# Order of the loads of replicated features in SyncE's queue: chunk by chunk

## What was changed

The queue of SyncE issues all three loads of `m_rep` of a chunk together. Load 2 of chunk 2 moves from behind ("m", 3, 1) to behind ("m", 2, 1), and load 2 of chunk 3 from behind ("m", 4, 1) to behind ("m", 3, 1).

```diff
-LOADS = [("store", 0, 0), ("w2", 0, 0), ("m", 0, 0), ("m", 0, 1), ("store", 1, 0), ("m", 0, 2), ("m", 0, 3), ("m", 1, 0), ("m", 1, 1), ("store", 2, 0),
-         ("x", 2, 0), ("m", 2, 0), ("m", 2, 1), ("store", 3, 0), ("x", 3, 0), ("m", 3, 0), ("m", 3, 1), ("m", 2, 2),
-         ("store", 4, 0), ("x", 4, 0), ("m", 4, 0), ("m", 4, 1), ("m", 3, 2), ("m", 4, 2),
-         ("copies", 0, 6)]
+LOADS = [("store", 0, 0), ("w2", 0, 0), ("m", 0, 0), ("m", 0, 1), ("store", 1, 0), ("m", 0, 2), ("m", 0, 3), ("m", 1, 0), ("m", 1, 1)]
+for _c in range(BY_SQUARES, NC):
+    LOADS += [("store", _c, 0), ("x", _c, 0), ("m", _c, 0), ("m", _c, 1), ("m", _c, 2)]
+LOADS += [("copies", 0, 6)]
```

## The program it belongs to

```python
x0 = e                                    # (1024, 32, 16): the looked-up rows
xk = x0
for W in (W0, W1, W2):                    # 64 outputs each
    xk = relu(einsum('bmd,bhd,mhk->bkd', x0, xk, W))
    outs.append(sum(xk, axis=2))
h = relu(concat(outs, dense) @ W_top1 + b_top1)
y = relu(h @ W_top2 + b_top2) @ W_top3
```

## The kernel as it stood

| | |
|---|---|
| median of 3 runs | 128.86 us (128.71 to 129.97) |
| profiled execution, its own time | 127.76 us |
| its span on the slowest core (5) | 126.0 us |
| spans of cores 0 to 3 | 121.3, 116.6, 121.4, 116.5 us |
| spans of cores 4 to 7 | 123.5, 126.0, 120.3, 125.1 us |
| busy on core 5: TensorE, VectorE, GpSimd, ScalarE | 97.3, 76.2, 73.5, 18.3 us |

### One profiled run, no edit

The page is one execution under the profiler, slowest core; times in us unless marked ns, Lnnn a source line. Parts: engine busy times, 40 slices in busy tenths (PEclk is TensorE's granted clock), DMA queues, the critical chain, the costliest instruction groups (busy, mean ns, idle before and its releaser), DMA issues.

```text
span 126.0 us, 2111 instructions; the slowest of 8 cores (116.5 to 126.0 us)
## 1 busy us (share of the span) xinstructions
PE 97.3 (77%) x812; PEld 65.8 (52%) x812; DVE 76.2 (60%) x100; ACT 18.3 (15%) x46; POOL 73.5 (58%) x59
## 2 busy tenths in 40 slices
PE   4861939995939960007994999988995899999993
PEld 4861738884919750005962566543551133256691
DVE  2031028749790597001999999908949999992111
ACT  0401602400000120001100100304031303020111
POOL 0178627373835888720691000999949979999100
PEclk9999985999996899855599999999999999999999
DMA  2892575670389515997269981287923300000000
GB/s 60 202 297 53 129 233 146 110 285 5 51 156 290 153 17 100 274 257 234 63 174 271 279 310 54 45 200 174 360 78 79 87 0 0 3 16 0 0 0 0
DMA packets 10184, 16.52 MB, mean 131 GB/s; under 512 B 2459, under 2 KB 7085, under 8 KB 10174
## 3 DMA queue, kind: packets, MB, share of 16 engines
q1 hardware_dynamic: 4814, 11.34, 30.4%
q10 hardware_dynamic: 4336, 4.79, 14.3%
q0 software_dynamic: 1024, 0.26, 3.8%
HBM read 12.94 MB, written 0.52 MB: 107 GB/s over the span
## 4 chain that ended last, share of the span: by engine, by line
PE 29%; DMA 25%; POOL 14%; another core or an unknown queue 12%; issue 10%; DVE 3%; ACT 3%; SPq 1%; DVEq 0%; ACTq 0%; POOLq 0%
PE slot_acc L614 16%; DMA m_rep<-x_scratch 9%; POOL gath L332 9%; DMA gath<-in_tables,rows_sb 5%; DMA early_sb<-in_early 5%; POOL prod_pool L348 5%; DMA rep_sb<-state 4%; DVE prod L392 3%; PE rep L669 2%; PE rep L560 2%; DMA x_scratch<-gath 2%; PE rep L688 1%; PE rep L604 1%; ACT state L475 1%
## 5 line engine op out<-in xcount | busy, mean ns | idle before, releaser
L392 DVE TENSOR_TENSOR prod<-m_rep,rep 128x1024 f32<-128x1024 f32 (+1 forms) x61 | 55.4, 970 | 19.5 <-PE rep L604 10.9
L614 PE MATMUL slot_acc<-prod,w_sb 128*64 128x128 f32 (+2 forms) x464 | 51.0, 362 | 5.1 <-issue 3.3
L348 POOL TENSOR_TENSOR prod_pool<-m_rep,rep_sb 128x512 f32<-128x512 f32 (+1 forms) x23 | 41.6, 1843 | 21.1 <-DMA rep_sb<-state 20.4
L332 POOL DMA_INDIRECT gath<-in_tables,rows_sb x32 | 31.7, 992 | 22.1 <-ACT state L475 9.6
L614 PEld LDWEIGHTS slot_acc<-prod,w_sb 128*64 128x64 f32 x464 | 31.8, 149 | 21.6 <-issue 8.4
L614 PE MATMUL slot_acc<-prod_pool,w_sb 128*64 128x256 f32 (+1 forms) x112 | 17.8, 429 | 0.9 <-POOL prod_pool L348 0.9
L604 PE MATMUL rep<-state,early_sb 128*128 128x128 f32 (+1 forms) x32 | 7.3, 379 | 11.8 <-ACT state L475 11.8
L392 DVE TENSOR_TENSOR layer_prod<-m_rep,x_rep 128x1024 f32<-128x1024 f32 (+1 forms) x6 | 12.2, 2060 | 4.3 <-DMA m_rep<-x_scratch 4.3
L614 PEld LDWEIGHTS slot_acc<-prod_pool,w_sb 128*64 128x64 f32 x112 | 7.6, 137 | 8.9 <-POOL prod_pool L348 3.7
L604 PEld LDWEIGHTS rep<-state,early_sb 128*128 128x128 f32 x32 | 5.3, 231 | 13.2 <-ACT state L475 12.2
L509 ACT COPY rep<-rep_sb 128x512 f32<-128x512 f32 (+1 forms) x12 | 6.4, 552 | 36.4 <-DMA rep_sb<-state 23.2
(11 more groups left out here) (42 smaller groups left out, 33.6 us busy)
## 6 DMA issues: line engine op xcount, KB each, us to landing
m_rep<-x_scratch SPq DMA_DIRECT2D x6, 768.0 KB, 10.4
m_rep<-x_scratch SPq DMA_DIRECT2D x5, 512.0 KB, 6.9
rep_sb<-state ACTq DMA_DIRECT2D x20, 128.0 KB, 2.7
m_rep<-x_scratch SPq DMA_DIRECT2D x4, 256.0 KB
wt_sb<-in_wt SPq DMA_DIRECT2D x2, 512.0 KB
x_rep<-x_scratch SPq DMA_DIRECT2D x3, 256.0 KB, 3.0
early_sb<-in_early ACTq DMA_DIRECT2D x1, 544.0 KB, 5.9
early_sb<-in_early ACTq DMA_DIRECT2D x1, 512.0 KB, 7.4
```

What stands on the lines that cost most here:

```text
L332: pool.indirect_dma_start(out=gath[c][:, g, :], out_offset=None, in_=tables, in_offset=bass.IndirectOffsetOnAxis(ap=rows_sb[:, n:n + 1], a ...
L348: last = nc.gpsimd.tensor_tensor(unit[:, :, at:at + COLS[c]], m_rep[c][:, t:t + count, :], state_rep.to_broadcast([128, count, COLS[c]]), ...
L392: return nc.vector.tensor_tensor(dst, in0, in1[:, None, :].to_broadcast(list(in0.shape)), ALU.mult)
L614: last = nc.tensor.matmul(acc[i % 2][K * a:K * a + K, 0:len(chunks) * h], w_sb[l][:, v, t0 + k, :], tile[:, :, a, :], start=start and k == ...
```

## On the chip

Run time went down by 1.4%.

| | before | with the change |
|---|---|---|
| median of all runs, first session | 128.52 us (20 runs, 127.62 to 129.97) | 128.20 us (20 runs, 125.88 to 131.02) |
| median of all runs, a second session | 129.30 us (17 runs) | 128.12 us (6 runs) |
| ratio to before, first session | | 0.986, 95% interval 0.981 to 0.991 |
| mean span of the 8 cores, all runs, first session | not recorded | 121.94 us (20 runs) |
| the same, second session | 122.74 us (17 runs) | 122.07 us (6 runs) |

A forecast was written before the change was run, and what follows sets the result against it. The prediction took slot 5's ReLU, held by chunk 4's tiles and ScalarE's copies, to bound the path to slot 7; -1.1 + 0.8 = -0.3 us on 128.86 gave 128.5 us, range 126.5 to 130.5 us.

The forecast's parts named there:

- -1.1 us for slot 5: At the ReLU of slot 5, on the path to slot 7: it can come only 1.1 us earlier than 86.59.
- +0.8 us for the gathers: At chunk 3's last gathers: chunk 2's tiles, leaving earlier, delay them, entered in the sum as +0.8 us.
- slot 5 no longer waits for GpSimd: GpSimd's share of slot 5 on core 7, which waited 10.84 us for chunk 3's last tiles, would begin before 76.11.
- The floor that the forecast took from ScalarE's copies: ScalarE is busy with issues and copies until 85.48 us, so slot 5's ReLU, at 86.59, gains only 1.1 us.
- The sentence beside it: VectorE's part of slot 5 stays behind chunk 4's own tiles, unchanged in the queue, with 6.54 us of waiting before 71.55.
- The cost: Chunk 2's last tiles leave at about 36 us, before chunk 3's gathers land, delaying the last gathers 0.7 to 1 us.
- its way to the end: The gathers' delay of 0.7 to 1 us passes through chunk 3's store and loads to chunk 4's gathers and tiles.
- The rival: Gathers queue behind the whole moved piece, chunks 3 and 4 2.7 us late, about 130.5 us; over 1% slower had 0.26.
- a faster side: A core whose ScalarE sat behind the late replica of slot 5 could win 2 us.

## Looking back

### Why the time came out as forecast, though neither term of its sum held

The kernel before takes 128.5 us and the changed one 128.2 us in the medians of 20 runs each; in the mean of the eight cores' spans the gain is 0.7 to 0.8 us. The main cause that the time hardly moves is that the two moved loads, 768 KB each, work against each other where it counts. Two transfers gate the middle of the kernel: the first five tiles of chunk 4, which its layer 0 needs, and the replica of slot 5, a copy of chunk 3's layer-0 state over the partitions, which travels beside them. With chunk 3's last tiles moved alone, four loads lay between the stores of chunks 3 and 4, the gating tiles came late and the mean span grew by 1.1 us. With chunk 2's moved alone, chunk 4's store came 2.0 us sooner after chunk 3's, but the replica came late behind the bulk (11.3 us instead of 8.8 before), and the span did not change; with the two loads behind the gating tiles held back as well, the replica took 6.0 us and the mean span was 0.9 us below before. Moved together they leave three loads between the stores, as before, and one load fewer behind the gating tiles. The pair is better than its halves, -0.7 to -0.8 us where they add up to +1.1. Where this remainder comes from stays open: holding back the last load too gave nothing more (121.80 against 121.94 us), and the profiled executions show no gain up to the layer-0 state of chunk 4, which came 45.0 us behind chunk 2's store before, and 45.3 and 45.7 with the change.

Point by point:

- The forecast of 128.5 us, a small gain inside a wide range, was met: 128.2 us. That is luck in good part, as of the two terms of its sum, -1.1 us for slot 5 and +0.8 us for the gathers, neither held. (The sum gives 128.56 us.) The forecast had split its chances almost evenly between a gain of over 1% and no change within 1%, and the measures fall on both sides: the ratio is 0.986, the medians are 0.3 and 0.9% lower.
- **The gain, "slot 5 no longer waits for GpSimd", failed.** The forecast took GpSimd's wait of 10.84 us on core 7, which ended at 76.11 us, for a wait on the path. TensorE had no use for it: it works off layer 0 of chunk 4 first and then eight units of slot 5 without a gap, and reached GpSimd's first unit only at 82.00. The floor that the forecast took from ScalarE's copies (85.48 us) hung on chunk 4 too: these copies are of slot 6's replicas and began 5.6 us behind the layer-0 state of chunk 4, before and with the change. In the means of the cores the ReLU of slot 5 came 7.4 to 7.7 us behind that state in seven of the eight profiled executions, wherever chunk 3's last tiles lay. The eighth is the kernel that held them back until a replica had landed, and there it took 10.5 us. Before the change those tiles were in time. On core 7 the ReLU of slot 5 did come 4.7 us earlier, in the mean of the cores it didn't (82.74 against 82.76 us).
- The sentence beside it, that chunk 4's own tiles keep their place and hold VectorE as before, was right and was the key: these tiles are the gate. The forecast used it only as a limit on the gain.
- **The cost was mis-sized, and its way to the end failed.** The forecast put the delay of chunk 3's store at 0.7 to 1 us; it was 1.6 us (13.6 to 15.2 us behind chunk 2's store). It was then to pass through to chunk 4. Chunk 4's store did come 0.8 and 1.3 us later in two executions (28.6 and 29.1 against 27.9 us behind chunk 2's), but not by that way: where the 768 KB of chunk 2's last tiles were not loaded at all, the delay at chunk 3's store had all but vanished (14.0 us), yet chunk 4's store came 28.8 us behind chunk 2's and the kernel was no faster than the change (128.20 against 128.12 us). GpSimd issues chunk 4's gathers without regard to chunk 3's store, the last 21 to 22 us after chunk 2's store in every kernel (means of the cores).
- The rival, both chunks 2.7 us late and about 130.5 us, did not happen: chunk 3's store was 1.6 us late, chunk 4's 0.8 to 1.3 us. Its time is near to what chunk 3's tiles moved alone gave (130.04 us), by another way.
- The replica of slot 5 stands in the forecast only as a faster side, a core that could win 2 us, and in no term of its sum. Its two transfers of 128 KB are issued by ScalarE while SyncE's bulk is in flight. In the mean of the cores it took from the layer-0 state of chunk 3 to the copy of that replica 8.8 us before, 9.9 us with the change (so it came later, not earlier), 11.3 us with chunk 2's tiles moved alone and 6.0 us with the trailing bulk held back. The Trainium skill (DMA: Bandwidth & Descriptors, Issuing engines are not separate DMA queues) says that transfers started by different engines run on the same 16 DMA engines and interleave; these numbers agree.

### What to carry to other kernels

Before a long wait is booked as a gain, look when its consumer would have used the result: here GpSimd waited 10.8 us for tiles, and TensorE came for the product 3.5 us after it was done. In a busy transfer queue, judge a reordering by the bytes ahead of and beside the transfer that gates, with other engines' small transfers among them, and test each moved piece alone: one half cost 1.1 us, the other gave nothing, the pair gained 0.7 to 0.8 us. When runs scatter by 1 us and the gain is less, the mean of all cores' spans over all runs says more than the slowest core. Intervals between events, averaged over the cores of one execution, show where a microsecond or more went, and no less.

### What the runs showed of the hardware

- Small gathers land later beside another engine's bulk. From the issue of chunk 3's last gather to the store that it releases it took 3.2 to 3.9 us (means of the cores) in the three kernels in which SyncE issued 1,280 KB of chunk 2's `m_rep` shortly before, and 4.9 to 5.2 us in the five executions with 2,048 KB. For chunk 4's gathers the same took 5.6 to 7.6 us in all kernels.
- Bulk behind a transfer in the same queue may hold it up as well: with chunk 2's last tiles moved ahead and the two loads behind chunk 4's first five tiles held back, VectorE finished the products of these tiles 12.8 us after store 4 instead of 14.1. With one of them held back it did not (14.3 against 14.1 us with the change), so this rests on one execution of one kernel, and stays open.
